# Persistent values folded into the output matrix, in a local-attention and retrieved-experts kernel

### What does this kernel compute?

```python
x = L0_attn_x                                  # (2, 2048, 256) float32
xn = layernorm(x)
x = x + attn(xn) + experts(xn)

# attn: 16 heads of 64, windows of 128 tokens, 16 persistent keys and values per head
h = rmsnorm(xn, gamma)
q, k, v = split(h @ w_qkv, 3)                  # folded to (B, nw, HEADS, 128, 64)
k = concatenate([pm_k, k], axis=3)
v = concatenate([pm_v, v], axis=3)
sim = where(mask, q @ k.T * 64 ** -0.5, -inf)  # 128 x 144 per window and head
out = softmax(sim) @ v                         # heads side by side: 1024 wide
out @ w_out                                    # 1024 -> 256

# experts: 8 heads, product keys 64 x 64, top 8 of them, 4096 experts of width 256
```

### Which lines change?

The persistent values are multiplied with the output matrix once, in the first block: `turn_pmv` transposes `pmv_bd` in eight pieces, ScalarE copies them into `o`, and `fold_pmv` multiplies them with `wout` in eight float32 matmuls into `pvb`, which then holds `pmw` (128 x 512: two halves of 256 columns). The three 512-column matmuls at the end of each half go away. GpSimd's copy of the persistent probabilities now multiplies by the reciprocal row sum in place of one, so they are normalised, and `project` takes six more 256-column matmuls, `pmT` times `pmw`. The reciprocal is done ahead of the rest of `normalise`. The transposes of the persistent probabilities stand in other places, the last of them (`pm3`) behind `wo0`, and their low parts are split by `empty_pm`, for `pm3` inside the next block. The expert stage is not touched.

```diff
-            wout_h, wout_l, pmv_h, pmv_l, oT_l, pmT_l = (
+            wout_h, wout_l, pmw_h, pmw_l, oT_l, pmT_l = (
                 place.enter_context(nc.sbuf_tensor(name, shape, F32R)) for name, shape in (
-                    ("wout_h", [P, CH, D]), ("wout_l", [P, CH, D]), ("pmv_h", [P, 2, 8 * DH]),
-                    ("pmv_l", [P, 2, 8 * DH]), ("oT_l", [P, CH, P]), ("pmT_l", [P, 2, P])))
+                    ("wout_h", [P, CH, D]), ("wout_l", [P, CH, D]), ("pmw_h", [P, 2, D]),
+                    ("pmw_l", [P, 2, D]), ("oT_l", [P, CH, P]), ("pmT_l", [P, 4, P])))
         upw_h = shared("upw_h", [P, LO, D], F16)
         upw_l = shared("upw_l", [P, LO, D], F16)
         unscale = shared("unscale", [P, W * NI], F32)
...
-                    + [("tab0", "D"), ("pm0", "D"), ("sc0", "A"), ("sc1", "A"), ("pm1", "D"), ("sc2", "A"),
-                       ("sc3", "A"), ("tab1", "D"), ("pm2", "D"), ("oT0", "D"), ("oT1", "D"), ("zT0", "D"), ("zT1", "D"),
-                       ("pm3", "D"), ("wo0", "D")])
+                    + [("tab0", "D"), ("sc0", "A"), ("pm0", "D"), ("sc1", "A"), ("sc2", "A"), ("pm1", "D"),
+                       ("sc3", "A"), ("tab1", "D"), ("oT0", "D"), ("oT1", "D"), ("zT0", "D"), ("zT1", "D"), ("pm2", "D"),
+                       ("wo0", "D"), ("pm3", "D")])
             NU = len(USES)
             UI = {name: n for n, (name, _) in enumerate(USES)}
             NA = sum(e == "A" for _, e in USES)
...
                         if half >= 2:
                             pool.wait_ge(aux_full, NU * i + UI[f"pm{half - 2}"] + 1)
 
                         pool.tensor_tensor(out=probpm[:, half % 2], in0=prob[half % 2][:, :, 0:PM],
-                                           in1=one[:].unsqueeze(2).broadcast_to([P, 8, PM]),
+                                           in1=recip[:].unsqueeze(2).broadcast_to([P, 8, PM]),
                                            op=ALU.mult).then_inc(pm_packed, 1)
 
-                pool.wait_ge(c_roots, 4)
+                pool.wait_ge(c_roots, 3)
                 roots(0)
                 body(0)
                 with pool.Fori(1, NI) as i:
...
+
+                def pmv_turned(a):
+                    act.wait_ge(pw_ps, a + 1)
+                    act.activation(o[:, a * BANK:(a + 1) * BANK], ptb[:].rearrange("p c t -> p (c t)"),
+                                   ACT.Copy).then_inc(pw_ev, 1)
 
                 def oT_half(m):
                     return oT_h[:, 4 * (m % 2):4 * (m % 2) + 4, :]
...
                         act.wait_ge(sc_split, 4)
-                        act.wait_ge(d_pmv, 16 * 8)
-                        act.activation(pmv_h[:], pmv_bd[:], ACT.Copy).then_inc(split_hi, 1)
+                        act.wait_ge(pw_all, 1)
+                        act.activation(pmw_h[:], pvb[:].rearrange("p (a d) -> p a d", a=2), ACT.Copy).then_inc(split_hi, 1)
                         act.wait_ge(d_wout, 16)
                         act.activation(wout_h[:], wout[:], ACT.Copy).then_inc(split_hi, 1)
 
...
-                        act.activation(pmT_h[:, half % 2], bank(f"pm{half}")[:, 0:P], ACT.Copy).then_inc(pm_hi, 1)
+                        act.activation(pmT_h[:, half], bank(f"pm{half}")[:, 0:P], ACT.Copy).then_inc(pm_hi, 1)
 
                     def z_high():
                         act.wait_ge(st_z, 16 * i + 16)
...
                             z_high()
-                        if n % 2 == 0 and n > 0:
+                        if n == 3 or n == 5:
                             pm_high(n // 2 - 1)
                         if n == 0:
                             empty_v(2)
@@ -702,6 +712,7 @@
                         act.activation(probT[n % 2][:], ptb[:], ACT.Copy).then_inc(pt_ev, 1)
                         if n == 0:
                             empty_v(3)
+                    pm_high(2)
                     pm_high(3)
                     if scale_up:
                         act.wait_ge(d_up, 16)
...
 
+                def empty_pm(i, half):
+                    dve.wait_ge(aux_full, NU * i + UI[f"pm{half}"] + 1)
+                    src = bank(f"pm{half}")[:, 0:P]
+                    dve.wait_ge(pm_hi, 4 * i + half + 1)
+                    dve.tensor_tensor(out=pmT_l[:, half], in0=src, in1=pmT_h[:, half].bitcast(F32),
+                                      op=ALU.subtract).then_inc(aux_dve, 1)
+
                 def body(i, first, own):
 
                     later = []
@@ -876,6 +894,8 @@
                             if n < 2:
                                 continue
                             piece()
+                            if n == 2:
+                                empty_pm(i - 1, 3)
                             if n == 2 or n == 3:
                                 oT_lo(ptb[:], 4 * i - 3 + n, n - 2, late_lo)
                             if n == WO1_AFTER:
...
                             "p e (j k) -> p e j k", k=KJ), axis=AX.X, op=ALU.max, negate=True).then_inc(max_done, 1)
 
-                    def empty_pm(half):
-                        dve.wait_ge(aux_full, NU * i + UI[f"pm{half}"] + 1)
-                        src = bank(f"pm{half}")[:, 0:P]
-                        dve.wait_ge(pm_hi, 4 * i + half + 1)
-                        dve.tensor_tensor(out=pmT_l[:, half % 2], in0=src, in1=pmT_h[:, half % 2].bitcast(F32),
-                                          op=ALU.subtract).then_inc(aux_dve, 1)
-
-                    def normalise(half):
+                    def inverse(half):
                         dve.wait_ge(exp_done, NG * i + 2 * half + 2)
                         if half > 0 or not first:
                             dve.wait_ge(norm_done, 4 * i + half)
+                            dve.wait_ge(pm_packed, 4 * i + half)
                         dve.reciprocal(recip[:], rowsum[:, 2 * half:2 * half + 2].rearrange("p a b -> p (a b)")
                                        ).then_inc(rcp, 1)
+
+                    def normalise(half):
                         dve.wait_ge(rcp, 4 * i + half + 1)
                         dve.wait_ge(pv_done, 4 * i + half + 1)
                         dve.tensor_tensor(
...
                             normalise((n - 3) // 2)
+                        if n % 2 == 0 and n > 0:
+                            inverse(n // 2 - 1)
                         if n + 1 < NG:
                             maxima(n + 1)
                         if n == 1:
@@ -931,8 +949,8 @@
                             for w in range(W):
                                 dve.wait_ge(aux_full, NU * i + UI[f"zT{w}"] + 1)
                                 split_z(w, bank(f"zT{w}"), W * i + W + w + 1, aux_dve)
-                        if n % 2 == 0 and n > 0:
-                            empty_pm(n // 2 - 1)
+                        if n == 3 or n == 5:
+                            empty_pm(i, n // 2 - 1)
                         for piece in share[n][:-1]:
                             piece()
                         if n == 6:
...
-                    empty_pm(3)
+                    inverse(3)
+                    empty_pm(i, 2)
                     dve.wait_ge(tab_ready, W * i + W)
                     dve.memset(spare[:], 0.0)
                     own[0]()
...
                 wsc_low(2)
                 wsc_low(3)
-                for n, (lo, rows, hi) in enumerate(((pmv_l, pmv_bd, pmv_h), (wout_l, wout, wout_h))):
-                    dve.wait_ge(split_hi, n + 1)
-                    dve.tensor_tensor(out=lo[:], in0=rows[:], in1=hi[:].bitcast(F32),
-                                      op=ALU.subtract).then_inc(split_lo, 1)
+                dve.wait_ge(split_hi, 1)
+                dve.tensor_tensor(out=pmw_l[:], in0=pvb[:].rearrange("p (a d) -> p a d", a=2), in1=pmw_h[:].bitcast(F32),
+                                  op=ALU.subtract).then_inc(split_lo, 1)
+                dve.wait_ge(split_hi, 2)
+                dve.tensor_tensor(out=wout_l[:], in0=wout[:], in1=wout_h[:].bitcast(F32),
+                                  op=ALU.subtract).then_inc(split_lo, 1)
                 dve.wait_ge(c_iota, 1)
                 body(0, True, choose(dve, 0, 0)[:2])
...
 
-                def project(b):
+                def project(b, w):
                     for c in range(CH):
-                        last = split3(pe, b[:, 0:D], oT_h[:, c], oT_l[:, c], wout_h[:, c], wout_l[:, c], c == 0,
-                                      c == CH - 1)
+                        split3(pe, b[:, 0:D], oT_h[:, c], oT_l[:, c], wout_h[:, c], wout_l[:, c], c == 0, False)
+                    for a in range(2):
+                        last = split3(pe, b[:, 0:D], pmT_h[:, 2 * w + a], pmT_l[:, 2 * w + a], pmw_h[:, a], pmw_l[:, a],
+                                      False, a == 1)
                     last.then_inc(aux_full, 1)
+
+                def turn_pmv(a):
+
+                    pe.wait_ge(d_pmv, 16 * 8)
+                    pe.wait_ge(w_pow, 1)
+                    if a == 1:
+                        pe.wait_ge(pw_ev, 1)
+                    for c in range(4):
```

(54 more changed lines are left out.)

### Where does the old version spend its time?

One profiled execution on the slowest core, in us unless ns is written; L12 is line 12 of the kernel. 1 busy time (PEld: TensorE's weight loads), 2 busy tenths in 40 slices (PEclk: granted clock), 3 DMA queues, 4 the chain that ended last, 5 costly groups with the idle time before them and its releaser, 6 DMA issues. The chain is left out here.

```text
span 1731.8 us, 45388 instructions
## 1 busy us (share of the span) xinstructions
PE 1670.6 (96%) x16962; PEld 1410.6 (81%) x16962; DVE 1468.5 (85%) x4652; ACT 860.1 (50%) x2134; POOL 95.1 (5%) x224
## 2 busy tenths in 40 slices
PE   5999999999999999999986999999999999999999
PEld 5677777777877777777775889998988899998888
DVE  5488888888888888888867898999999999989996
ACT  2655566555566555666545444444444444444442
POOL 1000000000000000000004000000000000000000
PEclk9999999999999999999988999999999999999999
DMA  8011110111100111101300000000000000000000
GB/s 296 6 41 41 39 32 20 33 41 39 41 25 21 39 41 39 32 20 35 136 28 10 7 25 24 23 17 11 18 23 23 23 23 20 20 6 23 24 29 14
DMA packets 44984, 60.65 MB, mean 35 GB/s; under 512 B 5504, under 2 KB 38272, under 8 KB 44416
## 3 DMA queue, kind: packets, MB, share of 16 engines
q1 hardware_dynamic: 44928, 59.92, 10.7%
HBM read 43.98 MB, written 15.93 MB: 35 GB/s over the span
## 5 line engine op out<-in xcount | busy, mean ns | idle before, releaser
L1448 ACT ACTIVATE tok_h<-early 128x512 f16<-128x512 f32 x256 | 161.3, 630 | 281.8 <-DVE early L1542 281.3
L328 PE MATMUL ups<-upw_h,tok_l 128*128 128x256 f16 x1024 | 280.3, 274 | 1.6 <-DVE tok_l L1550 1.6
L330 PE MATMUL ups<-upw_h,tok_h 128*128 128x256 f16 x1024 | 280.2, 274 | 0.0
L329 PE MATMUL ups<-upw_l,tok_h 128*128 128x256 f16 x1024 | 280.2, 274 | 0.0
L330 PE MATMUL dps<-zb,wd_h 128*128 128x256 f16 x1024 | 279.1, 273 | 0.0
L329 PE MATMUL dps<-zb,wd_h 128*128 128x256 f16 x1024 | 279.1, 273 | 0.0
L328 PE MATMUL dps<-zb,wd_l 128*128 128x256 f16 x1024 | 279.1, 273 | 0.0
L1438 ACT ACTIVATE early<-dps,undo_d 128x512 f32<-128x512 f32 x256 | 175.9, 687 | 179.9 <-PE dps L330 179.0
L1542 DVE SCALAR_TENSOR_TENSOR early<-cps,g_s,early 128x512 f32<-128x512 f32 x256 | 189.3, 745 | 52.3 <-ACT early L1438 32.4
L666 ACT ACTIVATE prob<-sim,negmax 128x144 f32<-128x144 f32 x512 | 188.1, 392 | 25.9 <-DVE negmax L888 25.9
L1550 DVE TENSOR_TENSOR tok_l<-early,tok_h 128x512 f16<-128x512 f32 x256 | 174.6, 682 | 3.7
(11 more groups left out here) (221 smaller groups left out, 3725.2 us busy)
## 6 DMA issues: line engine op xcount, KB each, us to landing
xin<-in_L_attn_x SPq DMA_DIRECT2D x17, 256.0 KB, 3.9
rows<-in_L_ffn_expert_up SPq DMA_DIRECT2D x1, 4096.0 KB, 13.6
z_scratch<-zhl SPq DMA_DIRECT2D x16, 256.0 KB, 2.0
share<-in_L_ffn_expert_up SPq DMA_DIRECT2D x8, 512.0 KB, 3.9
xres<-in_L_attn_x SPq DMA_DIRECT2D x16, 256.0 KB, 2.8
out<-y SPq DMA_DIRECT2D x32, 128.0 KB, 1.7
share<-in_L_ffn_expert_down SPq DMA_DIRECT2D x8, 512.0 KB, 3.8
early<-in_L_ffn_expert_down SPq DMA_DIRECT2D x1, 4096.0 KB, 12.0
```

The source lines that it names most:

```text
L328: pe.matmul(outp, wl, xh, start=first, stop=False)
L329: pe.matmul(outp, wh, xl, start=False, stop=False)
L330: return pe.matmul(outp, wh, xh, start=False, stop=last)
L1448: act.activation(tok_piece(tok_h, n), tok_piece(g, n), ACT.Copy).then_inc(tok_hi, 1)
```

### What were the times without the change?

| | before |
|---|---|
| time, median of 3 runs | 1728.94 us |
| time of the profiled execution | 1733.52 us |
| its span | 1731.8 us |
| TensorE matmul (PE) busy | 1670.6 us, 96% |
| TensorE weight load (PEld) busy | 1410.6 us, 81% |
| VectorE (DVE) busy | 1468.5 us, 85% |
| ScalarE (ACT) busy | 860.1 us, 50% |
| GpSimd (POOL) busy | 95.1 us, 5% |
| mean granted clock of TensorE | 0.987 of full |

### Did it help?

New time over old: 0.9915, so faster.

The kernel after takes 1714.83 us (median of 4 runs, 1713.67 to 1716.90) against 1728.82 us of the kernel before beside it: ratio 0.9915, 95% interval 0.9903 to 0.9928, faster by 14.0 us. The profiled executions have spans of 1731.8 and 1715.2 us, 16.6 us apart.

The account below looks back on a forecast made before the run. The prediction took TensorE to pace the attention stage. From 1729 us it took 26 us for 16 blocks at about 1.6 us and added 5 us for the fold and last output product: 1708 us, 1699 to 1719 in 8 cases of 10.

Parts of the forecast that it names:

- matmuls at the ends of the halves: Attention stage: removing three 512-column matmuls, 0.81 us, at the end of each half, four times per block, saves 3.24 us.
- matmuls added to the output products: Output products: six 256-column matmuls in each of two, 12 at 0.12 us, add 1.44 us per block.
- order of the persistent tiles and of the bank uses, with its waits: Each block: 0.47 us gained at the second transpose of `o`, 0.6 us lost to two other waits.
- TensorE sets the pace, so what leaves its stream shortens the stage: Attention stage: PE busy 296.58 of 300 us, VectorE 255.27; removed matmuls shorten it if VectorE and ScalarE keep up.
- two new waits: Each block: first `qk` use waits until `wo0` is emptied, last groups come closer to ScalarE's exponentials; 0.6 us for both.
- The second transposes of `o` no longer wait, 0.47 us: Second transpose of `o`: no wait for a persistent tile's low part, which cost 7.0 us in 15 blocks, 0.47 each.
- The first `qk` matmul of a block now waits for VectorE's sum: Block start: first `qk` use waits for VectorE's 0.42 us sum emptying `wo0`; part of 0.6 us for two waits.
- The added matmuls cost 0.12 us each: Output products: each added 256-column matmul takes 0.12 us of TensorE's stream, 12 of them 1.44 us per block.
- The fold costs 4.5 us in the first block, nearly all exposed: First block: eight float32 products 3.4 us and eight transposes 0.9 us delay splits and first exponentials; 4.5 us, nearly all exposed.
- 0.7 us more for the last output product: Last output product: 0.7 us more, added to the fold's 4.5 us as a one-time cost.
- The strongest way to the other side, VectorE as pacemaker at the seam of two blocks: Block seam: VectorE paces, waits lose 2.3 us per block in place of 0.6; about 1734 us; slower had chance 0.04.

### Why was the prediction right in direction and 7 us too low?

The forecast was 1708 us, 1699 to 1719; measured were 1714.83 and 1715.53 us. The main cause of the gain is a shorter stream of TensorE, which paces nearly all of a block: the four sets of three 512-column matmuls of the persistent values went, and twelve matmuls of 256 columns came. With the former left out of the kernel before, it took 1694.47 instead of 1732.16 us, 37.7 us less; with the latter left out of the kernel after, it took 1690.87 instead of 1715.5 us, so they gave about 24.7 us back. The difference of the two, 13 us, is most of the gain. The new order of the work adds 0.48 us per block, some 7.7 us, and the fold in the first block takes 4.4 us away.

In us per block of 16 (a block lasted 52.77 us before and 51.42 us after):

| term | predicted | measured |
|---|---|---|
| matmuls at the ends of the halves | -3.24 | -2.30 |
| matmuls added to the output products | +1.44 | +1.43 |
| order of the persistent tiles and of the bank uses, with its waits | -0.47 + 0.6 | -0.48 |
| sum | -1.67, taken as -1.6 | -1.35 |

- **TensorE sets the pace, so what leaves its stream shortens the stage.** Right for three of the four halves. Wrong for half 2 (groups 4 and 5): its matmuls stood just ahead of the transposes of the last group's probabilities, and those start when ScalarE has finished its exponentials. From the transposes of `o` to those of the probabilities it took 4.41 us with the four sets and 4.41 us without any of them; the wait at the end rose from 0.17 to 0.77 us. This is the step that failed: four times 0.81 us was counted, three times 0.77 us was paid out. The forecast did set 0.6 us per block aside for two new waits, at the start of a block and ahead of ScalarE's exponentials. That softened the error, but half 2 alone lost its whole 0.77 us.
- **The second transposes of `o` no longer wait, 0.47 us.** Right, and the new order as a whole was worth 0.48 us per block, measured between two kernels without any persistent matmul, one in the old order (50.47 us per block) and one in the new (49.99 us). That the end of this wait is what the order gains is read from the traces and was not tried by itself: ScalarE gets the second half of `o` without a pause and starts its exponentials 0.65 us sooner, so the stretch that ScalarE holds went from 4.41 to 3.77 us, and 0.14 us were lost at the seam of two blocks.
- **The first `qk` matmul of a block now waits for VectorE's sum.** Right and small: 0.57 us in place of 0.43 us from the first transposes of a block to it.
- **The added matmuls cost 0.12 us each.** Right: 1.43 us per block.
- **The fold costs 4.5 us in the first block, nearly all exposed.** The size was right by luck: the first probabilities came 4.40 us later than in the kernel before, and without the fold they came 4.09 us earlier than with it. The way to it was wrong twice. The eight instructions in 0.85 us, from which its price was scaled, are four float32 products of two instructions each, so a product of 64 columns costs 0.21 us and not 0.11 us; and four times the columns do not cost four times that. The fold's eight products are 16 instructions in 3.46 us, 0.43 us each, twice the 0.21 us. The two errors cancelled.
- **0.7 us more for the last output product.** Counted twice: its six added matmuls are already among the twelve of each of 16 blocks. Without this slip the forecast would have been 0.7 us lower still.
- **The strongest way to the other side, VectorE as pacemaker at the seam of two blocks.** It did not come, but for one wait of 0.28 us in one of the blocks. Six of the added matmuls stand right at the seam, and leaving all twelve out gave their whole 1.43 us per block back. Doing four transposes of `o` twice some 3 us behind the seam cost 7.5 us, 0.45 us per block: TensorE paces there too. Doing four transposes of z twice ahead of the last group's probabilities left the time at 1714.51 us: there it does not.

The profiled executions differ by 16.6 us, and the first transposes of `o` in each block, which mark its place in time, say where. The first probabilities come 4.40 us later, the rest of the first block is 1.74 us shorter, from the first of these marks to the last, fifteen blocks, it is 771.71 in place of 791.50 us, 19.79 us less, and what stands behind is 0.53 us longer. In one of the fifteen blocks 0.46 us of the gain is missing: there TensorE waited near the start of the block for VectorE's low part of a persistent tile. The medians of the two comparisons differ by 14.0 and 17.7 us. Of the forecast's 21 us, 4 us are missing in the blocks. The rest against the 14.0 us is the scatter between runs and comparisons: the kernel before alone had medians from 1728.8 to 1733.2 us, and the first block's share of the slow clock changed from run to run. What sets that scatter beyond the first block was not tried.

### What carries over to other kernels?

When an engine is busy 96% of a stage, still ask of each piece of work that is removed what its next wait is: of four equal sets of matmuls, the one ahead of a wait on another engine gave nothing, the three others their full 0.77 us. A wait as small as 0.17 us in front of a group marked that place. A constant product that is folded once belongs where an engine waits anyway. Here its result stood at the head of ScalarE's and VectorE's splits, ahead of the much larger ones of the output matrix that the first maxima stand behind, so all of its 4 us were exposed. Doing those larger splits first would be the thing to try; it was not tried here.

### What did the runs show of the hardware?

- A float32 product is two instructions in the profile (a float32 transpose of 128 x 128 is one). With 256 columns the pair costs 0.43 us (16 instructions in 3.46 us) and with 64 columns 0.21 us (8 in 0.84 us), whereas a float32r matmul of 256 columns is one instruction and costs 0.12 us. The Trainium skill, "FP8 and Floating Point Precision", section "TensorE Precision Notes", says that true FP32 takes four passes through the array. At 256 columns the trace agrees roughly: 0.43 against 0.12 us is a factor of 3.6. At 64 columns the time is not a quarter but half of that at 256.
- Two executions of the same kernel can differ in the first block by the length of its stretch at 1.2 GHz: with about half of the 14 us from 58 us on at that clock, the way from the first probabilities to the first transposes of the next block took 32.53 us, with about a quarter 30.66 us.
